# Chunked delta rule: state and right sides as TensorE weights, results turned back between halves of projections

**Trace summary.** The page is one execution under the profiler, slowest core; times in us unless marked ns, Lnnn a source line. Parts: engine busy times, 40 slices in busy tenths (PEclk is TensorE's granted clock), DMA queues, the critical chain, the costliest instruction groups (busy, mean ns, idle before and its releaser), DMA issues. The chain is left out here.

```text
span 1822.0 us, 27598 instructions
## 1 busy us (share of the span) xinstructions
PE 1488.5 (82%) x10524; PEld 1004.0 (55%) x10524; DVE 1058.4 (58%) x2370; ACT 661.9 (36%) x1308; POOL 644.2 (35%) x1037
## 2 busy tenths in 40 slices
PE   5787787787869997867699899999999986787782
PEld 3353554544436664433467666676666776555661
DVE  4756556556223544468577777777777752255552
ACT  3062161351423221554254454544545432132112
POOL 3020020110000000012686667876778664110443
PEclk8999899899898998989799999999999986698897
DMA  2000000100002201251213442234422323321355
GB/s 57 1 1 1 24 2 1 47 2 1 13 16 67 74 24 37 79 123 42 60 24 64 82 82 42 53 70 82 82 44 51 65 47 70 113 81 47 92 124 137
DMA packets 222421, 96.63 MB, mean 53 GB/s; under 512 B 165833, under 2 KB 210930, under 8 KB 222290
## 3 DMA queue, kind: packets, MB, share of 16 engines
q1 hardware_dynamic: 216914, 82.29, 19.3%
q0 software_dynamic: 5376, 12.59, 2.8%
HBM read 63.15 MB, written 31.69 MB: 52 GB/s over the span
## 5 line engine op out<-in xcount | busy, mean ns | idle before, releaser
L1822 DVE SCALAR_TENSOR_TENSOR carried_x<-d_prep,k_cw,carried_x 128x511 f32<-128x511 f32 (+2 forms) x288 | 214.6, 746 | 23.6 <-ACT carried_x L1672 16.7
L1798 POOL TENSOR_TENSOR d_blk<-d_blk,k_small 64x30 f32<-64x30 f32 (+4 forms) x360 | 201.2, 559 | 28.2
L1476 PE MATMUL d_prep<-k_hT,k_w 128*128 128x512 f32 x384 | 189.1, 616 | 15.6 <-DVE carried_x L1822 5.2
L1794 POOL TENSOR_TENSOR k_small<-d_blk 64x30 f32<-64x30 f32 (+4 forms) x360 | 191.9, 533 | 27.3
L439 ACT ACTIVATE a_probs<-a_acc 128x896 f32<-128x896 f32 x128 | 117.1, 918 | 173.7 <-PE a_acc L264 107.9
L538 DVE TENSOR_REDUCE a_top<-a_turn 128x4 f32<-128x512 f32 (+3 forms) x240 | 147.7, 652 | 49.0 <-PE a_turn L226 40.4
L1507 PE MATMUL d_prep<-d_kq 128*128 128x256 f32 x384 | 103.1, 408 | 48.1 <-DVE d_AT L1865 25.8
L486 POOL TENSOR_TENSOR a_rstd<-a_rstd,a_mhalf 128x4 f32<-128x4 f32 x4 | 4.1, 1027 | 366.8 <-DVE a_rstd L590 366.8
L1507 PEld LDWEIGHTS d_prep<-d_kq 128*128 128x128 f32 x384 | 68.7, 196 | 84.2 <-DVE d_AT L1865 38.4
L1672 ACT ACTIVATE carried_x<-d_prep,k_cw 128x512 f32<-128x512 f32 x96 | 66.0, 687 | 125.5 <-PE d_prep L1476 125.2
L1476 PEld LDWEIGHTS d_prep<-k_hT,k_w 128*128 128x128 f32 x384 | 68.3, 197 | 76.9 <-issue 52.8
(11 more groups left out here) (352 smaller groups left out, 3355.2 us busy)
## 6 DMA issues: line engine op xcount, KB each, us to landing
d_alpha<-mid_alpha SPq DMA_DIRECT2D x48, 256.0 KB, 4.2
mid_x<-carried_x POOLq DMA_DIRECT2D x8, 512.0 KB, 3.4
carried_x<-mid_x SPq DMA_DIRECT2D x8, 512.0 KB, 3.9
mid_gate<-p_gate SPq DMA_DIRECT2D x4, 768.0 KB, 3.4
mid_v<-k_wide SPq DMA_DIRECT2D x4, 768.0 KB, 3.6
d_v_h<-mid_v SPq DMA_DIRECT2D x12, 256.0 KB, 6.7
d_gate_h<-mid_gate SPq DMA_DIRECT2D x12, 256.0 KB, 5.3
mid_a_blk<-d_AT SPq DMA_DIRECT2D x48, 64.0 KB, 2.5
```

The lines of the kernel that those rows point to most:

```text
L1476: last = nc.tensor.matmul(PB[f % 2][:], w[:, n % 2, i, k, :], hT[:, k, b * T:(b + 1) * T], start=k == 0, stop=k == CK - 1)
L1794: nc.gpsimd.tensor_tensor(pr, blk[:, 0:t, t:t + 1].broadcast_to([lanes, t, m]), blk[:, t:t + 1, t + 1:BLK].broadcast_to([lanes, t, m]), AL ...
L1798: nc.gpsimd.tensor_tensor(blk[:, 0:t, t + 1:BLK], blk[:, 0:t, t + 1:BLK], pr, ALU.subtract).then_inc(subst, 1)
L1822: ins = nc.vector.scalar_tensor_tensor(dst, PB[f % 2][:, 0:T - j], cw[:, n % 2, f % 2, TAPS - 1 - j:TAPS - j], dst, ALU.mult, ALU.add)
```

**Old kernel.**

| | us |
|---|---|
| median of 3 runs | 1827.52 (1825.85 to 1831.01) |
| the profiled execution, first to last instruction | 1822.0 |
| TensorE matmuls busy | 1488.5 (82%) |
| VectorE busy | 1058.4 (58%) |
| ScalarE busy | 661.9 (36%) |
| L1822, conv steps on VectorE, 288 of 746 ns mean | 214.6 |
| L1476, projections on TensorE, 384 of 616 ns mean | 189.1 |

**Reference program.**

```python
q = short_conv(h @ Wq, conv_wq); k = short_conv(h @ Wk, conv_wk)   # 4 taps, then silu
q, k = l2norm(q), l2norm(k)          # per head of 128 channels
def step(S, inp):                    # S: 128 x 32, per sequence and head
    qt, kt, vt, gt, bt = inp
    S = S * jnp.exp(gt)
    delta = (vt - kt @ S) * bt
    S = S + kt[:, None] * delta[None, :]
    return (S, qt @ S)
```

**Change tried.** The product of S with the keys and that with the queries become one: S is the weights (128 x 32 for each sequence, in its own group of 32 columns of the array), and keys and queries, 256 columns, stream through. The solve likewise takes R as weights and streams U. Both results then stand with the values on the partitions; ScalarE copies them to SBUF and TensorE transposes them back. A projection is issued as two halves (one for each of its two accumulating matmuls), and the transposes stand between the halves. On VectorE the three conv steps (taps) are placed singly around the small steps of the chunk; on ScalarE the scaling, the silu and the square of the convolution are placed anew.

```diff
@@ -1318,7 +1318,7 @@
         R = sb("R", [P, BATCH, D_V])
         S, S_decayed = sb("S", [P, BATCH, D_V]), sb("S_decayed", [P, BATCH, D_V])
         eps, from_S = sb("eps", [P, BATCH, D_V]), sb("from_S", [P, BATCH, D_V])
-        o, oqT, fqT = sb("o", [P, TILES, D_V]), sb("oqT", [P, P]), sb("fqT", [P, P])
+        o, oqT, fqT, epsT = sb("o", [P, TILES, D_V]), sb("oqT", [P, P]), sb("fqT", [P, 2 * P]), sb("epsT", [P, P])
         mean2 = sb("mean2", [P, TILES])
         mhalf = sb("mhalf", [P, TILES])
         o_out = kept.o_out
...
@@ -1464,17 +1465,22 @@
 
         @block.tensor
         def _(pe):
+            def project_half(n, f, k):
+                b, i = f // 2, f % 2
+                if k == 0:
+                    if f == 0 and n >= 2:
+                        pe.wait_ge(w_in[n % 2], 64 * (n // 2))
+                    if f >= 2:
+                        pe.wait_ge(conved, 8 * n + f - 1)
+                    elif n:
+                        pe.wait_ge(attn, 8 * n)
+                last = nc.tensor.matmul(PB[f % 2][:], w[:, n % 2, i, k, :], hT[:, k, b * T:(b + 1) * T], start=k == 0, stop=k == CK - 1)
+                if k == CK - 1:
+                    last.then_inc(proj, 1)
+
             def project(n, f):
-                b, i = f // 2, f % 2
-                if f == 0 and n >= 2:
-                    pe.wait_ge(w_in[n % 2], 64 * (n // 2))
-                if f >= 2:
-                    pe.wait_ge(conved, 8 * n + f - 1)
-                elif n:
-                    pe.wait_ge(attn, 8 * n)
                 for k in range(CK):
-                    last = nc.tensor.matmul(PB[f % 2][:], w[:, n % 2, i, k, :], hT[:, k, b * T:(b + 1) * T], start=k == 0, stop=k == CK - 1)
-                last.then_inc(proj, 1)
+                    project_half(n, f, k)
 
             def sum_squares(n, half):
                 if n or half:
@@ -1519,7 +1525,13 @@
 
             def turn_past(n, c):
                 pe.wait_ge(fqT_ready, (CH - 1) * n + c)
-                nc.tensor.transpose(DB[:, P:2 * P], fqT[:], ident[:]).then_inc(fq_turned, 1)
+                for i in range(2):
+                    last = nc.tensor.transpose(DB[:, (2 + i) * P:(3 + i) * P], fqT[:, i * P:(i + 1) * P], ident[:])
+                last.then_inc(fq_turned, 1)
+
+            def turn_eps(n, c):
+                pe.wait_ge(epsT_ready, CH * n + c + 1)
+                nc.tensor.transpose(LB[1][:, 1, :], epsT[:], ident[:]).then_inc(eps_turned, 1)
 
             def turn_keys(n, some):
                 for b in some:
@@ -1598,25 +1610,27 @@
                 for c in range(CH):
                     if c:
                         pe.wait_ge(s_ready, (CH - 1) * n + c)
-                        for b in range(BATCH):
-                            last = nc.tensor.matmul(LB[0][:, b, 0:D_V], kq[:, n % KQ_BUFS, 0, b, c * P:(c + 1) * P], S[:, b, :], start=True, stop=True)
-                        last.then_inc(from_k, 1)
                         if (CH - 1) * n + c > 1:
                             pe.wait_ge(fs_ready, (CH - 1) * n + c - 1)
                         for b in range(BATCH):
-                            last = nc.tensor.matmul(DB[32 * b:32 * b + 32, 0:P], S[:, b, :], kq[:, n % KQ_BUFS, 1, b, c * P:(c + 1) * P], start=True, stop=True)
+                            last = nc.tensor.matmul(DB[32 * b:32 * b + 32, 0:2 * P], S[:, b, :], kq[:, n % KQ_BUFS, :, b, c * P:(c + 1) * P], start=True, stop=True)
                         last.then_inc(from_q, 1)
                         turn_out(n, c - 1)
                     if ahead:
-                        project(n + 2, 2 * c)
+                        project_half(n + 2, 2 * c, 0)
                     if c:
                         turn_past(n, c)
+                    if ahead:
+                        project_half(n + 2, 2 * c, 1)
                     pe.wait_ge(r_ready, CH * n + c + 1)
                     for b in range(BATCH):
-                        last = nc.tensor.matmul(LB[1][:, b, 0:D_V], U[:, b * CH + c, :], R[:, b, :], start=True, stop=True)
+                        last = nc.tensor.matmul(LB[1][32 * b:32 * b + 32, 0, :], R[:, b, :], U[:, b * CH + c, :], start=True, stop=True)
                     last.then_inc(solved, 1)
                     if ahead:
-                        project(n + 2, 2 * c + 1)
+                        project_half(n + 2, 2 * c + 1, 0)
+                    turn_eps(n, c)
+                    if ahead:
+                        project_half(n + 2, 2 * c + 1, 1)
                         if c == 2:
                             sum_squares(n + 2, 0)
                         if c == 3:
...
@@ -1665,11 +1679,14 @@
                 if n >= KQ_BUFS:
                     act.wait_ge(o_ready, CH * (n - 2))
 
-            def convolve(n, f):
+            def scale(n, f):
                 act.wait_ge(proj, 8 * n + f + 1)
                 if f >= 2:
                     act.wait_ge(silued, 8 * n + f - 1)
                 nc.scalar.activation(conv[:, f % 2, :], PB[f % 2][:], ACT.Copy, scale=cw[:, n % 2, f % 2, TAPS - 1:TAPS]).then_inc(scaled, 1)
+
+            def convolve(n, f):
+                scale(n, f)
                 if f == 6:
                     keep_sums(n, 0)
                 if f:
@@ -1677,8 +1694,6 @@
                     if f % 2 == 0:
                         square(n, f // 2 - 1)
                 if f == 7:
-                    if n >= 2:
-                        keep_out(n - 2, CH - 1)
                     silu(n, 7)
                     square(n, 3)
 
@@ -1692,7 +1707,13 @@
                 act.wait_ge(from_q, (CH - 1) * n + c)
                 if (CH - 1) * n + c > 1:
                     act.wait_ge(fq_turned, (CH - 1) * n + c - 1)
-                nc.scalar.activation(fqT[:], DB[:, 0:P], ACT.Copy).then_inc(fqT_ready, 1)
+                nc.scalar.activation(fqT[:], DB[:, 0:2 * P], ACT.Copy).then_inc(fqT_ready, 1)
+
+            def keep_eps(n, c):
+                act.wait_ge(solved, CH * n + c + 1)
+                if CH * n + c:
+                    act.wait_ge(eps_turned, CH * n + c)
+                nc.scalar.activation(epsT[:], LB[1][:, 0, :], ACT.Copy).then_inc(epsT_ready, 1)
 
             def recur(n):
                 ahead = n + 2 < D_H
@@ -1703,10 +1724,23 @@
                         keep_out(n, c - 1)
                         keep_past(n, c)
                     if ahead:
-                        convolve(n + 2, 2 * c)
-                        convolve(n + 2, 2 * c + 1)
-                if not ahead:
-                    keep_out(n, CH - 1)
+                        if c:
+                            silu(n + 2, 2 * c - 2)
+                        scale(n + 2, 2 * c)
+                    keep_eps(n, c)
+                    if ahead:
+                        if c == CH - 1:
+                            keep_sums(n + 2, 0)
+                        if c:
+                            silu(n + 2, 2 * c - 1)
+                            square(n + 2, c - 1)
+                        scale(n + 2, 2 * c + 1)
+                if ahead:
+                    silu(n + 2, 6)
+                keep_out(n, CH - 1)
+                if ahead:
+                    silu(n + 2, 7)
+                    square(n + 2, 3)
 
             def prepare(n):
                 begin(n)
@@ -1815,15 +1849,18 @@
         def _(dve):
             rows = [slice(b * CH, (b + 1) * CH) for b in range(BATCH)]
 
+            def tap(n, f, j):
+                if j == 1:
+                    dve.wait_ge(scaled, 8 * n + f + 1)
+                else:
+                    dve.wait_ge(cchain, 2 * (8 * n + f) + j - 1)
+                dst = conv[:, f % 2, j:T]
+                nc.vector.scalar_tensor_tensor(dst, PB[f % 2][:, 0:T - j], cw[:, n % 2, f % 2, TAPS - 1 - j:TAPS - j], dst, ALU.mult, ALU.add)\
+                    .then_inc(cchain if j < TAPS - 1 else conved, 1)
+
             def convolve(n, f):
-                dve.wait_ge(scaled, 8 * n + f + 1)
                 for j in range(1, TAPS):
-                    dst = conv[:, f % 2, j:T]
-                    ins = nc.vector.scalar_tensor_tensor(dst, PB[f % 2][:, 0:T - j], cw[:, n % 2, f % 2, TAPS - 1 - j:TAPS - j], dst, ALU.mult, ALU.add)
-                    if j < TAPS - 1:
...
@@ -1892,26 +1929,33 @@
                 for c in range(CH):
                     r_src = by_b(v_h[:, n % 3, :, :], c)
                     if c:
-                        dve.wait_ge(from_k, (CH - 1) * n + c)
-                        nc.vector.tensor_tensor(R[:], LB[0][:, :, 0:D_V], decays_of(0, n, c), ALU.mult).then_inc(rchain, 1)
+                        if ahead:
+                            tap(n + 2, 2 * c - 2, 3)
+                            tap(n + 2, 2 * c - 1, 1)
+                            tap(n + 2, 2 * c - 1, 2)
+                        dve.wait_ge(fq_turned, (CH - 1) * n + c)
+                        nc.vector.tensor_tensor(R[:], DB[:, 2 * P:3 * P].rearrange("p (b v) -> p b v", b=BATCH), decays_of(0, n, c), ALU.mult).then_inc(rchain, 1)
```

(31 more changed lines are left out.)

**Outcome.** Change in run time: -0.36%.

The changed kernel took 1823.88 us (median of 7 runs), the kernel before 1831.01 us beside it: ratio 0.9964, 95% interval 0.9950 to 0.9978, that is 6.6 us faster (4.0 to 9.2). Slightly slower, 1834 us, had been forecast.

The account below looks back on a forecast made before the run. It took most of TensorE's saving as off the path, with the later right side and solution cancelling it. 0.45 us per head over ten heads (4.5 us) plus 2 us for the last two: 1827.5 + 6.5 = 1834 us, range 1816 to 1847.

Parts of the forecast that it names:

- 0.45 us for each of the ten heads: Heads that project ahead: chunk 0's gain of about 0.3 us against chunk 3's loss of 0.75 us; 4.5 us slower in all.
- TensorE needs 1 us less per chunk: Recurrence, each chunk: merged product 0.55 us for 1.01, solve about 0.4 for 0.98, two added transposes about 0.3 us together.
- In chunks 1 and 2 the later right side, the conv steps and the turned solution cancel this: Right side 2.4 us after the state (before: 1.2), solution used at 5.2 (before: 4.5); TensorE's saving cancelled, no change.
- VectorE waits only between a new state and its first product: Recurrence of the kernel before: TensorE nearly always busy, VectorE waiting nowhere else, so most of TensorE's saving off the path.
- Chunk 0 gains 0.3 us: First chunk of a head: no state read, 1.54 us of conv before the state instead of 2.31; about 0.3 us faster.
- Chunk 3 loses 0.75 us: Last chunk of a head: two convs of 2.31 us still follow the solution, next head's correlations wait; 0.75 us slower.
- The last two heads add 2 us: Last two heads, pure chains of small steps: 2 us slower in all.
- The turn behind the recurrence stays as it was: Stretch from a head's last solution to the next head's first right side: not treated on its own, no term in the sum.
- The strongest way to the other side: Right side and turned solution in time everywhere, nearly 1 us kept in three chunks of ten heads: about 1798 us.

**Why the prediction was wrong.**

The cause of the measured 6.6 us (4.0 to 9.2) is TensorE's shorter queue in the recurrence; in the heads that project ahead most of its gain was taken back in the turn behind it, by GpSimd's pace and by TensorE's clock. With S and R as weights the small products of a chunk took 1.0 us on TensorE instead of 2.35; a head's recurrence, first right side to last solution, went from 31.5 to 30.3 us. The new order without the new products left it at 31.3 us, and that kernel was slower than the one before (ratio 1.0043), as TensorE's clock fell behind five heads. With the merged product but the old solve it was 30.7 us. So of the 1.2 us half belongs to the merged product, a third to the solve and 0.2 us to the order. The new products in the old order were not run, so that they would gain as much without it is not shown. But heads 1 to 9 as a whole went only from 57.18 to 57.05 us. The 5.3 us that the two profiles show lie to 3.3 us in the last two heads, which have no projections ahead, and to 2.0 us in the ten others.

The forecast was 6.5 us slower: 0.45 us for each of the ten heads and 2 us for the last two. That the measured 1823.88 us still lies within its range of 1816 to 1847 us is luck: its steps erred in size and in sign. Point by point:

- *TensorE needs 1 us less per chunk.* Right: the merged product took 0.57 us up to the next instruction (0.55 estimated), the solve 0.43 us (0.4), in place of 2.35 us together, and the two added transposes cost some 0.2 us (0.3).
- *In chunks 1 and 2 the later right side, the conv steps and the turned solution cancel this.* This step failed, and it made the forecast slower instead of faster. The mechanism was there, VectorE's three conv steps did stand ahead of the right side, but it was mis-sized. They took 2.18 us and began at the state's own end, so the right side was taken 2.1 us behind the state and not 2.4; the odd projection waited for its conv only until 3.4 us and not 3.9; the solution came at 4.7 us and not 5.2. Each chunk gained 0.5 to 0.7 us and not nothing.
- *VectorE waits only between a new state and its first product.* This holds for chunk 1 before the change (0.79 us there, none ahead of the next state). But it also waited 1.13 us for TensorE ahead of the third state of head 4 (the row at 1165.44 us in the trace of the kernel before), so TensorE's time was on the path there too.
- *Chunk 0 gains 0.3 us.* 0.2 us measured: the first solution came 0.7 us later, the state 0.9 us sooner behind it.
- *Chunk 3 loses 0.75 us.* It lost 0.24 us, by the same mis-sized chain (the solution 4.70 us after the state instead of 4.46).
- *The last two heads add 2 us.* The sign was wrong: they gained 3.3 us. A chunk there took 7.19 us instead of 7.74. At 1.2 GHz, at which these heads mostly run, the key product had taken 1.92 us and the solve 1.75 us; now the merged product took 1.08 us and the solve 0.65 us, which outweighed the copies and transposes.
- *The turn behind the recurrence stays as it was.* This was taken for granted, put at nothing, and is wrong by 1.1 us per head. Two things take time there. GpSimd inverts the diagonal blocks of one head while the recurrence of another runs; it starts from the weighted keys of one turn and ends in the middle of the next, where its last passes hold up VectorE's small steps (0.78 and 0.87 us instead of 0.17 each). A recurrence that gets faster only brings VectorE to these steps sooner. In the kernel before, VectorE came to them just as GpSimd got through (mostly one such step of 0.5 us), so GpSimd's pace was hardly seen. And TensorE's pauses in the turn got longer (1.52 us to 0.32 and 1.90), behind which its clock fell to 1.2 GHz for 3.4 us in six of ten heads. With GpSimd's part cut and the pauses filled the turn took 25.28 us, and as much in the kernel before with the same cut (25.27 or 25.28): without these two it does stay as it was.
- Which of the two took the gain can be told: filling TensorE's pauses with idle transposes kept the clock at 2.4 GHz throughout and gained nothing (ratio 0.9963, heads of 57.07 us). Cutting six steps off GpSimd's substitution as well brought the heads to 55.58 us, against 56.77 us in the kernel before with the same cut: the whole 1.2 us. So GpSimd's pace is what binds, and the clock comes next: with the cut but without the fills the heads took 56.47 us. Neither removal alone gives the gain back, since where one cost is gone the other stays or comes up.
- *The strongest way to the other side, TensorE's saving of 1 us kept in three chunks of ten heads, 1798 us.* It took the whole saving of TensorE as kept and saw no engine behind TensorE. With GpSimd's part cut and the clock kept up the kernel does take 1796.54 us, but some 17 us of that are the cut itself (1811.24 us in the kernel before).

What stays open is whether another placing of TensorE's real work in the turn would keep the clock up without idle transposes; it wasn't tried. Nor is it shown why the clock fell behind some heads and not behind others with the same pause.

**What to carry to other kernels.**

When a loop of several engines gets shorter on the engine that bounds it, look for the engine whose own loop around the same iteration is only a little shorter; here GpSimd, busy for 36% of the whole span but for 411.01 of 550 us (75%) in the stretch from 920 to 1470 us, held heads of 57.18 us at 57.05 when 1.2 us had been cut from them. It showed here not as a wait but as busy time: VectorE's small steps sometimes took several times their usual length. The matmuls of the solve with 32 moving columns took as long as their weight loads, and with the narrow operand as weights in four column groups the loads nearly vanish. The weight loads (PEld) of the solve before and after:

```profile
1153.15 0.97 PEld L1616 LDWEIGHTS d_rec<-d_R,d_U 128*128 128x128 f32 x8 [0.29 <-issue]
```

```profile
1038.18 0.16 PEld L1627 LDWEIGHTS d_rec<-d_U,d_R 128*32 128x32 f32 x8 [0.76 <-DVE d_R L1939]
```

The solve so took 0.43 us instead of 0.98, and each transpose back, placed between halves of other work, cost TensorE some 0.1 us.

**What the runs showed of the hardware.**

- Two pauses of TensorE in each turn, mostly of 1.5 and 1.8 us, left the clock at 2.4 GHz in all of heads 0 to 9 of the kernel before, also in the two heads where the second took 2.16 or 2.17 us. With pauses in nearly the same places of 1.6 and 1.9 to 2.2 us (only the order changed), of 1.5 and 2.2 us (old solve) or, in the changed kernel, of 1.9 us and more it fell in five to eight of ten heads. So the length of one pause does not tell whether it falls. Behind a fall a turn was mostly 1.1 to 1.7 us longer than in the same kernel without one, but 0.4 to 0.5 us in the changed kernel, where it took the place of GpSimd's hold-up. A kernel whose work ahead of a pause is placed anew can so lose more than it gains: the kernel with only the order changed was 0.43% slower although its recurrence was 0.2 us per head shorter.
- Filling one pause moved the fall to the next (eight heads, kernel 0.25% slower than before). Filling both left no fall in any of the ten heads.
- Eight matmuls into four column groups, of 128, 256 and 512 columns each, took 0.43, 0.64 and 1.06 us in all; two of 512 columns on the whole array took 1.04 us. The Trainium skill says in "TensorEngine Tiling (Array Packing)", section "Key Properties", that tiles of the array load and multiply independently; the last two times agree with it.
